# A ring of seven PSUM banks instead of eight in a two-layer recurrent attention kernel

## The chip, the cores and the metric

The kernel runs on one core of one Trainium2 chip. The metric is the time of one execution on the device in microseconds (us). A core has a matrix engine (TensorE, PE in the profile, with its weight loads as PEld), a vector engine (VectorE, DVE), a scalar engine (ScalarE, ACT), a general engine (GpSimd, POOL) and a queue that issues transfers (SyncE, SP). TensorE writes its results into PSUM, which this kernel uses as eight banks of 128 partitions x 512 float32. ACT and DVE read the banks out into SBUF.

## The reference, cut to what matters

There are 16 batch items of 256 tokens x 128 features. Each item passes two layers:

```
xn = layernorm(x)
x  = x + linear_attention_16_heads(xn) * silu(softmax_attention_and_8_experts(xn))   # layer 0
xn = layernorm(x)
x  = x + gated_linear_attention_and_mlp(xn) * silu(8_experts_top1(xn))               # layer 1
```

The part of layer 0 that the change touches most is the causal softmax attention:

```
scores = einsum('bqhd,bkhd->bhqk', q, k) * scale        # 16 heads of 8, 256 x 256
probs  = softmax(where(causal, scores, min))
attn   = einsum('bhqk,bkhd->bqhd', probs, v)
```

All arithmetic that matters here is in float32. The masks are bfloat16.

## The kernel before, in words

An item passes four stages: A (both attentions of layer 0), B (its eight experts), C (attention and MLP of layer 1) and D (its eight experts). The program is a software pipeline over the items, written by hand. `SEGMENTS` (line 34) says which stages run together: AB once (item 0), ABC once (item 1), ABCD in a loop of 14 passes (A, B and C of items 2 to 15, each beside D of the item before), then CD and D. (What exactly runs beside what does not matter here, except that a pass of the loop takes some 170 us and holds 174 uses of a bank.) Items are counted from 0; "item 7" below is the pass that runs stage A of item 7.

Within a pass every engine has its order written out: the expert products of B and D (functions `moe0`, `moe1`) are sown between the steps of A and C so that TensorE has work while ACT and DVE finish a step.

Every result of TensorE is a **use** of a PSUM bank and has a name. `uses_in_order` (line 40) lists the names in the order in which TensorE opens them, and `psum_plan` (line 131) deals the banks out round robin: the i-th use gets bank `i % RING`. Each bank has two semaphores. `fills(use)` raises "full" with the last product of the use, `frees(use)` raises "free" with the last instruction of ACT or DVE that reads it, and before its first product TensorE waits with `emptied(use)`, line by line, until the previous user of the same bank has been read. So TensorE can open a use only when the use `RING` places before it in the list has been read. `read_out` waits for the reading of a named use because its data are needed, whichever bank it has.

The names that matter below, in the order of stage A:

- `num00` to `num13`: eight numerator banks of the linear attention (line 589). Right before them stand the expert uses `h30`, `h31` and `yy2` of stage D (lines 488 and 495), which ACT reads at line 894 and DVE at line 1156.
- `sc0` to `sc11`: twelve banks of scores (mask at line 605, products at 611 or 613), of which DVE takes the row maxima (line 1275). They come as three parts of four banks. `s0` (line 621) stands between `sc3` and `sc4`.
- `mT0`, `mT1`: the maxima transposed (line 627). DVE adds them to q (line 1285).
- `e0` to `e11`: the scores once more, transposed and with the maximum taken off, again three parts of four banks. Part 1 (`e0` to `e3`) and part 3 (`e8` to `e11`) first write a mask (line 634) and then the products (line 637); part 2 (`e4` to `e7`) has products only, for it lies under the diagonal. ACT takes the exponentials (line 944), bank by bank.
- after them the expert step `moe1(6)` (lines 488 and 495), and in item 0 and 1, which have no stage D beside them, the sums at line 650.

In stage C the matter is `tk00` to `tk11` (line 702, read by DVE at line 1371), then `a3`, `b3`, `y2` of an expert, then `d00` to `d11` (mask at line 710, product at 711, read by ACT at line 1005), `te00` to `te11` (line 715) and `tv00` to `tv11` (line 719).

The three parts of e are written like this. All four waits of a part stand ahead of its products, and for part 2, where there is no mask, they all end up before the first product:

```
for part, (kt, t) in enumerate(((0, 0), (0, 1), (1, 1))):
    pe.wait_ge(*read_out(f"mT{t}"))
    uses = [f"e{4 * part + g}" for g in range(NKV)]
    for use in uses:
        pe.wait_ge(*emptied(use))
        if kt == t:
            mm(bank(use), identb[:, :], diag_mask_T, start=True, stop=False)
    for g, use in enumerate(uses):
        rows = slice(32 * g, 32 * g + HD + GR)
        mm(bank(use), kr[rows, kt * P:(kt + 1) * P], qr[rows, :, t * P:(t + 1) * P],
           start=(kt != t), stop=True).then_inc(*fills(use))
```

On ACT the twelve exponentials stand behind the two `rstd` steps of `norms1` (lines 859 and 861), which wait for a chain of DVE instructions that itself starts after line 1285. (In item 0 there is no `norms1` and the exponentials start as soon as their bank is full.)

Of the kernel before, what the change touches and what calls it, by code (L numbers as in the profile page):

```python
# [33 lines left out]
SEGMENTS = [("AB", 1), ("ABC", 1), ("ABCD", B - 2), ("CD", 1), ("D", 1)]  # L34


RING = 8
EB = 4

def uses_in_order(stages):  # L40
# [90 lines left out]
def psum_plan():  # L131

    plans, uses, nxt, total = [], [], 0, [0] * RING
    for stages, times in SEGMENTS:
        plan, n = {}, [0] * RING
        for i, name in enumerate(uses_in_order(stages)):
            b = (nxt + i) % RING
            n[b] += 1
            plan[name] = (b, total[b] + n[b])
        if times == 1:  # L140
            nxt = (nxt + len(plan)) % RING
        plans.append(plan)
        uses.append(n)
        total = [total[b] + n[b] * times for b in range(RING)]
    return plans, uses
# [21 lines left out]
def build(nc, A, out, debug=None):  # L167
# [4 lines left out]
    with ctx:  # L172
# [104 lines left out]
        def sem(name):  # L277
            if name not in sems:
                sems[name] = ctx.enter_context(nc.semaphore(name))
            return sems[name]  # L280

        for b in range(RING):
            sem(f"bank{b}_full"), sem(f"bank{b}_free")
# [1266 lines left out]
```

## Time and profile before

| | |
|---|---|
| median of three runs | 2836.0 us (2833.92 to 2840.38) |
| the profiled execution | 2836.0 us, its span 2834.2 us |
| TensorE | busy 2579.6 us, 91% of the span, 21120 products |
| TensorE weight loads | busy 1942.4 us, 69% |
| VectorE | busy 1508.9 us, 53% |
| ScalarE | busy 1542.2 us, 54% |
| chain that ended last | PE 75%, ACT 9%, DVE 9%, issue 5% |
| granted TensorE clock, mean | 0.941 |
| transfers | 29 GB/s over the span |

The busy time of an engine is the time in which it had an instruction running. The idle time of an engine before an instruction is put down to what released it: an instruction of another engine, or "issue" where nothing in the profile held it. The granted clock is 1.00 where TensorE runs at 2.4 GHz and 0.50 where it runs at 1.2 GHz.

### The profile page before, as it was taken

To read this page: it belongs to the slowest core of one execution; us is meant where nothing else is said; L and a number is where in the kernel's file an instruction comes from. 1 tells how busy PE (TensorE), PEld (TensorE's weight loads), DVE (VectorE), ACT (ScalarE), POOL (GpSimd) and SP (SyncE) were. 2 spreads that over 40 slices of the span, in tenths; PEclk is the share of its full clock that TensorE was granted. 3 is DMA by queue.
4 is the path that set the end of the run, shared out by engine and by line. 5 is a ranking of instruction groups with operands and counts; after the bars stand their busy time and mean duration, and the time that the engine had idled before them with its cause. 6 is when DMAs were issued, how large, how long until landed. Compare 5 with 4: busy or idle time off the path is not lost.

```text
span 2834.2 us, 54269 instructions
## 1 busy us (share of the span) xinstructions
PE 2579.6 (91%) x21120; PEld 1942.4 (69%) x21120; DVE 1508.9 (53%) x3781; ACT 1542.2 (54%) x2721; POOL 76.9 (3%) x40
## 2 busy tenths in 40 slices
PE   4789999999999899999998989899999999999987
PEld 3457757676776767767676676767767777676757
DVE  4355655465554656545466554656545466554533
ACT  1536475474745637475374745637466373745653
POOL 0000000000000000000000000000000000000000
PEclk9789999999999999999999999999999999999989
DMA  4000000100001000010100101001000010001011
GB/s 150 1 32 2 31 34 9 51 7 31 34 24 42 9 24 35 31 34 10 34 24 31 34 24 42 2 31 35 31 34 9 24 34 31 34 17 47 2 62 33
DMA packets 31411, 85.37 MB, mean 30 GB/s; under 512 B 4127, under 2 KB 13351, under 8 KB 30632
## 3 DMA queue, kind: packets, MB, share of 16 engines
q1 hardware_dynamic: 31144, 81.64, 8.4%
q8 instruction: 188, 3.08, 0.4%
q14 instruction: 79, 0.65, 0.1%
HBM read 79.53 MB, written 2.10 MB: 29 GB/s over the span
## 4 chain that ended last, share of the span: by engine, by line
PE 75%; ACT 9%; DVE 9%; issue 5%; SPq 1%; DMA 0%; DVEq 0%; ACTq 0%
PE psum L488 7%; PE psum L495 7%; PE psum L468 4%; PE psum L690 4%; PE psum L550 4%; PE psum L650 3%; PE psum L520 3%; PE psum L475 3%; PE psum L794 2%; PE psum L538 2%; PE psum L741 2%; PE psum L621 2%; PE psum L577 2%; PE psum L558 2%; PE psum L719 2%
## 5 line engine op out<-in xcount | busy, mean ns | idle before, releaser
L894 ACT ACTIVATE gbuf<-psum,cols 128x256 f32<-128x256 f32 x512 | 202.4, 475 | 594.5 <-PE psum L495 578.2
L488 PE MATMUL psum<-x1T_s,ew 128*128 128x256 f32 x1024 | 269.6, 413 | 21.1 <-issue 21.1
L495 PEld LDWEIGHTS psum<-ew,gbuf 128*128 128x128 f32 x2048 | 254.6, 197 | 15.1 <-ACT gbuf L894 8.7
L495 PE MATMUL psum<-ew,gbuf 128*128 128x128 f32 x2048 | 257.7, 280 | 3.7 <-ACT gbuf L894 3.7
L488 PEld LDWEIGHTS psum<-x1T_s,ew 128*128 128x128 f32 x1024 | 200.7, 205 | 86.9 <-issue 61.0
L468 PE MATMUL psum<-hT_s,w13T 128*128 128x256 f32 x1024 | 243.3, 383 | 0.0
L1156 DVE SCALAR_TENSOR_TENSOR acc<-psum,small,acc 128x128 f32<-128x128 f32 x256 | 78.0, 346 | 306.9 <-PE psum L495 306.8
L468 PEld LDWEIGHTS psum<-hT_s,w13T 128*128 128x128 f32 x1024 | 191.4, 192 | 43.7 <-issue 22.0
L880 ACT ACT_TABLE_LOAD x144 | 184.8, 1283 | 2.7
L876 ACT ACT_TABLE_LOAD x128 | 164.2, 1283 | 35.8 <-PE psum L468 34.2
L1131 DVE TENSOR_TENSOR gbuf<-gbuf,psum 128x512 f32<-128x512 f32 x128 | 87.8, 686 | 146.4 <-ACT gbuf L876 146.4
L475 PEld LDWEIGHTS psum<-w2T,gbuf 128*128 128x128 f32 x1024 | 137.8, 199 | 25.7 <-DVE gbuf L1131 20.0
L1275 DVE TENSOR_REDUCE mneg<-psum 128x2 f32<-128x512 f32 (+1 forms) x192 | 117.8, 683 | 62.1 <-PE psum L611 38.2
L475 PE MATMUL psum<-w2T,gbuf 128*128 128x128 f32 x1024 | 144.6, 286 | 6.5 <-DVE gbuf L1131 6.5
L430 POOL TENSOR_TENSOR reg<-reg,qt 128x1024 f32<-128x1024 f32 x32 | 75.2, 2370 | 2697.2 <-DVE cd L1402 2697.2
L876 ACT ACTIVATE gbuf<-psum 128x512 f32<-128x512 f32 x128 | 76.4, 597 | 95.5 <-PE psum L468 94.4
L550 PE MATMUL psum<-wqkv,xT_s 128*128 128x512 f32 x256 | 115.1, 592 | 0.0
L944 ACT ACTIVATE big<-psum 128x512 f32<-128x512 f32 x192 | 97.1, 612 | 30.7 <-PE psum L637 30.7
L690 PE MATMUL psum<-xT_s,lqkvg 128*128 128x256 f32 x512 | 113.2, 379 | 0.0
L859 ACT ACTIVATE small<-small,cols 128x2 f32<-128x2 f32 x80 | 23.7, 296 | 157.1 <-DVE small L1075 125.3
L1135 DVE SCALAR_TENSOR_TENSOR acc<-psum,small,acc 128x128 f32<-128x128 f32 x224 | 78.1, 349 | 58.1 <-PE psum L475 54.1
L690 PEld LDWEIGHTS psum<-xT_s,lqkvg 128*128 128x128 f32 x512 | 96.3, 190 | 13.4 <-issue 1.0
(212 smaller groups left out, 4799.7 us busy)
## 6 DMA issues: line engine op xcount, KB each, us to landing
ew<-in_ew SPq DMA_DIRECT2D x128, 512.0 KB, 3.7
x<-in_x SPq DMA_DIRECT2D x16, 128.0 KB, 2.2
w13T<-in_w13T SPq DMA_DIRECT2D x1, 2048.0 KB
lqkvg<-in_lqkvg SPq DMA_DIRECT2D x1, 2048.0 KB
out<-y SPq DMA_DIRECT2D x16, 128.0 KB, 1.8
wqkv<-in_wqkv SPq DMA_DIRECT2D x1, 1536.0 KB, 6.4
w2T<-in_w2T SPq DMA_DIRECT2D x1, 1024.0 KB
wrope<-in_wrope SPq DMA_DIRECT2D x1, 640.0 KB, 7.5
```

Source lines behind the costliest of these rows:

```text
L468: last = mm(bank(f"{name}{e}")[:, c * N:(c + 1) * N], w13T[:, e, off + c * P:off + (c + 1) * P], hT[:, :], start=True, stop=True)
L475: last = mm(bank(f"y{e - 1}")[:, t * P:(t + 1) * P], g0[:, (e - 1) % 2, c, t * P:(t + 1) * P], w2T[:, e - 1, c, :], start=(c == 0), stop=( ...
L488: last = mm(bank(f"h{e}{j}")[:, a * N:(a + 1) * N], ew[:, e % EB, c * P:(c + 1) * P], x1T[:, :], start=True, stop=True)
L495: last = mm(bank(f"yy{e - 1}")[:, t * P:(t + 1) * P], r1[:, c, t * P:(t + 1) * P], ew[:, (e - 1) % EB, F1 + c * D:F1 + (c + 1) * D], start ...
L550: mm(bank(f"{name}{t}{c}"), xnT[:, t * P:(t + 1) * P], wqkv0[:, off + c * 512:off + (c + 1) * 512], start=True, stop=True).then_inc(*fills ...
L690: last = mm(bank(f"{name}{j}")[:, a * N:(a + 1) * N], lqkvg[:, off + pr * P:off + (pr + 1) * P], zT, start=True, stop=True)
L876: af(g0[:, e % 2, :, :], bank(f"a{e}").rearrange("p (c n) -> p c n", c=2), ACT.Silu).then_inc(*frees(f"a{e}"))
L880: act.preload_act_table_set("natural_log_exp_and_others")
L894: ins = af(r1[:, c, :], bank(f"h{e}{j}")[:, a * N:(a + 1) * N], ACT.Relu, bias=cols[:, 8 + 4 * e + c:9 + 4 * e + c])
L944: af(pT[:, n, :], bank(f"e{n}"), ACT.Exp, scale=float(HD) ** -0.5).then_inc(*frees(f"e{n}"))
L1131: v.tensor_tensor(gs, gs, bank(f"b{e}").rearrange("p (c n) -> p c n", c=2), ALU.mult).then_inc(*frees(f"b{e}"))
L1275: ins = v.tensor_reduce(mneg[:, int(n >= 4), col:col + hs], sc, AX.X, ALU.max, negate=True)
```

## The change

The number of banks dealt out goes from eight to seven. The PSUM tensor keeps its eight banks; the eighth is written by nobody. All else follows from `psum_plan`: the names and their order stay, each gets its bank modulo seven, and every `emptied` wait is for the use seven places before it in the list.

```
-RING = 8
+RING = 7
```

The order of products on TensorE is the same before and after. What differs is which bank each waits for, and with it where a register is set up for a wait. The first place is the e banks, in the loop (bank numbers are of the two plans, `bank4_free` and so on the semaphores that ACT or DVE raise). Before:

```order
L634 MATMUL psum<-cmask,identb 128x512 [waits bank0_free,bank6_free]
L634 MATMUL psum<-cmask,identb 128x512 [waits bank1_free]
L634 MATMUL psum<-cmask,identb 128x512 [waits bank2_free]
L634 MATMUL psum<-cmask,identb 128x512 [waits bank3_free]
L637 MATMUL psum<-qt,kr 128x512 x4
L637 MATMUL psum<-qt,kr 128x512 [waits bank6_free,bank5_free,bank7_free,bank4_free]
L637 MATMUL psum<-qt,kr 128x512 x3
L632 REGISTER_ALU [waits bank7_free]
L634 MATMUL psum<-cmask,identb 128x512 [waits bank0_free]
L634 MATMUL psum<-cmask,identb 128x512 [waits bank1_free]
```

And now:

```order
L634 MATMUL psum<-cmask,identb 128x512 [waits bank4_free,bank2_free]
L634 MATMUL psum<-cmask,identb 128x512 [waits bank5_free]
L634 MATMUL psum<-cmask,identb 128x512 [waits bank6_free]
L634 MATMUL psum<-cmask,identb 128x512 [waits bank0_free]
L637 MATMUL psum<-qt,kr 128x512 x4
L637 MATMUL psum<-qt,kr 128x512 [waits bank3_free,bank2_free,bank4_free,bank1_free]
L637 MATMUL psum<-qt,kr 128x512 x3
L632 REGISTER_ALU [waits bank3_free]
L634 MATMUL psum<-cmask,identb 128x512 [waits bank5_free]
L634 MATMUL psum<-cmask,identb 128x512 [waits bank6_free]
```

Before, `e0` had bank 0, `e7` had bank 7 and `e8` had bank 0 again: the wait for the reading of `e0` stood at the first mask of part 3. Now `e0` has bank 4 and so has `e7`: the wait for the reading of `e0` is among the four ahead of the first product of part 2, and the first mask of part 3 waits for `e1` (bank 5).

The second place is the first decay bank of stage C, in the loop, behind the expert product at line 475. Before:

```order
L475 MATMUL psum<-w2T,gbuf 128x128 x3
L707 ISA
L709 REGISTER_ALU [waits at3_ready]
L710 MATMUL psum<-dmask,identb 128x512 [waits bank2_free]
L711 MATMUL psum<-reg,strict 128x512
```

And now:

```order
L475 MATMUL psum<-w2T,gbuf 128x128 x3
L707 ISA
L710 MATMUL psum<-dmask,identb 128x512 [waits bank6_free,at3_ready]
L711 MATMUL psum<-reg,strict 128x512
```

The mask of `d00` waited for `nq3`, eight places before it, and now waits for `tk00`, seven places before it.

## Rows read from the trace of the kernel before

**Rows 1.** The page: busy engines, and granted clock in 40 slices.

```profile
PE 2579.6 (91%) x21120; PEld 1942.4 (69%) x21120; DVE 1508.9 (53%) x3781; ACT 1542.2 (54%) x2721; POOL 76.9 (3%) x40
...
PEclk9789999999999999999999999999999999999989
```

**Rows 2.** Who waited for whom, whole span: us, times, longest.

```profile
PE psum L634 <- DVE qt L1285: 30.3, 16, 2.0
...
PE psum L634 <- ACT big L944: 17.1, 14, 2.7
```

**Rows 3.** TensorE, e banks, item 7: start, us, engine, line, idle before.

```profile
1209.65 1.04 PE L634 MATMUL psum<-cmask,identb 128*128 128x512 bf16 x4 [2.03 <-DVE qt L1285]
1210.62 3.03 PE L637 MATMUL psum<-qt,kr 12*128 12x512 f32 x16
1215.28 2.07 PE L634 MATMUL psum<-cmask,identb 128*128 128x512 bf16 x4 [1.63 <-ACT big L944]
1217.28 2.09 PE L637 MATMUL psum<-qt,kr 12*128 12x512 f32 x8
1219.30 3.78 PE L488 MATMUL psum<-x1T_s,ew 128*128 128x256 f32 x8
```

**Rows 4.** The same stretch on ScalarE.

```profile
1214.21 0.30 ACT L859 ACTIVATE small<-small,cols 128x2 f32<-128x2 f32 x1 [1.81 <-DVE small L1075]
...
1214.65 4.00 ACT L944 ACTIVATE big<-psum 128x512 f32<-128x512 f32 x8
```

**Rows 5.** TensorE, the same stage of item 13.

```profile
2236.90 3.80 PE L637 MATMUL psum<-qt,kr 12*128 12x512 f32 x16
2240.87 2.07 PE L634 MATMUL psum<-cmask,identb 128*128 128x512 bf16 x4 [0.18 <-ACT big L944]
```

**Rows 6.** The same stage of item 0, TensorE and ScalarE.

```profile
85.42 4.03 ACT L944 ACTIVATE big<-psum 128x512 f32<-128x512 f32 x8 [17.98 <-PE psum L637]
...
87.04 1.89 PE L634 MATMUL psum<-cmask,identb 128*128 128x512 bf16 x4
...
88.85 2.09 PE L637 MATMUL psum<-qt,kr 12*128 12x512 f32 x8
...
90.87 1.08 PE L650 MATMUL psum<-big,v_s 128*32 128x512 f32 x4
```

**Rows 7.** Stretches around it in item 7: length, busy of each engine, PEclk.

```profile
1212.00:1224.00 12.00, 10.37 (x34) 4.99 (x31) 2.21 (x9) 6.84 (x16) 0.00 (x0) 0.50 0.00 0
1226.00:1238.00 12.00, 12.00 (x102) 7.99 (x95) 3.72 (x9) 6.25 (x16) 0.00 (x0) 1.00 0.01 1
```

**Rows 8.** The stretch of item 4 in the same view.

```profile
699.50:709.60 10.10, 8.34 (x30) 3.24 (x23) 2.42 (x12) 6.97 (x16) 0.00 (x0) 0.50 0.00 0
```

**Rows 9.** TensorE after the stage, item 7: expert products.

```profile
1231.11 1.99 PE L488 MATMUL psum<-x1T_s,ew 128*128 128x256 f32 x8
```

**Rows 10.** Timeline around the last four score banks, item 7.

```profile
1201.58 1.04 PE L605 MATMUL psum<-cmask,identb 128*128 128x512 bf16 x4
1201.67 3.08 DVE L1275 TENSOR_REDUCE mneg<-psum 128x2 f32<-128x512 f32 x5 [1.50 <-PE psum L613]
```

**Rows 11.** Timeline around the first decay bank, item 7.

```profile
1269.09 1.28 DVE L1371 COPY big<-psum 128x512 f32<-128x512 f32 x2
...
1269.55 0.38 PE L710 MATMUL psum<-dmask,identb 128*128 128x512 bf16 x1
```

**Rows 12.** Timeline of the CD pass: te banks.

```profile
2755.44 3.60 PE L715 MATMUL psum<-big,strict 128*128 128x512 f32 x8
...
2758.47 2.04 ACT L1005 ACTIVATE pbd<-psum 128x512 f32<-128x512 f32 x4
...
2759.10 2.41 PE L719 MATMUL psum<-lqkvg,xT_s 128*128 128x512 f32 x5
```

**Rows 13.** Timeline around the numerator banks, item 7.

```profile
1184.58 3.75 PE L589 MATMUL psum<-kvb,qt 128*128 128x130 f32 x32
1184.78 1.57 ACT L894 ACTIVATE gbuf<-psum,cols 128x256 f32<-128x256 f32 x4 [5.52 <-PE psum L495]
```

## The prediction

> **What bounds the kernel now.** I read the page first, then the list of waits, then timelines of single passes. The page shows TensorE busy for 91% of the span, ScalarE and VectorE for a little over half, and the granted clock near full nearly everywhere [rows 1]. TensorE is the bound, in a program order that the change leaves alone. So the change costs time exactly where TensorE comes to a use and the use seven places back isn't read yet, although the one eight places back is. It can save none by itself, since a ring of seven asks for everything that a ring of eight asked for, earlier or at the same time.
>
> The list of waits shows where TensorE already waits for a bank: before line 634, 17.1 us for the exponentials of line 944, and before the same line 30.3 us for line 1285 [rows 2]. That is one place in each pass, the twelve e banks. I then followed a whole pass and set, for each of its 174 uses, TensorE's first product against the end of the instruction that reads the use seven back. In three places the margin is negative.
>
> **The e banks.** The timeline of item 7 is to be read like this [rows 3]: four masks from 1209.65, then sixteen product records without a gap, which are part 1 and part 2; then 1.63 us idle, released by ACT's line 944; masks and products of part 3; at 1219.30 the experts. On ACT the eight exponentials of parts 1 and 2 begin only at 1214.65, behind the norm's step, and end at 1218.65, so one comes every 0.49 us and `e0` is free at about 1215.23 [rows 4]. TensorE starts 0.05 us later. Hence two thirds of the work (parts 1 and 2) lie ahead of that release before, and part 3 behind it. With seven banks `e7` shares the bank of `e0`, and all waits of part 2 stand before its first product: part 2 moves behind the release as well.
>
> What lies behind it now, from 1215.28: before, masks paced by ACT and part 3, until 1219.30, 4.02 us [rows 3]. With the change:
> - part 2: two parts take 3.80 us at the lower clock [rows 5], so 1.90;
> - four masks, no longer paced by ACT since `e1` to `e3` are free by then: 88.85 - 87.04 = 1.81 us [rows 6];
> - part 3: 1219.30 - 1217.28 = 2.02 us [rows 3].
>
> The sum is 5.73, so the experts start 1.71 us later. Could the fourth mask wait for `e4`? Part 2 has filled it some 1.1 us after its start; its exponential is fifth in the row on ACT and ends near 1217.2 [rows 4], while that mask comes at 1215.28 + 1.90 + 3 x 0.45 = 1218.5. No.
>
> This takes the lower clock for all of it. The rows bear that out: from 1212 to 1224 the granted clock is 0.50, that is 1.2 GHz, and 1.00 from 1226 [rows 7]; in item 4 it is 0.50 from 699.5 to 709.6 [rows 8]. It falls around the two idle stretches of this place (2.03 and 1.63 us [rows 3]), and of these the second grows from 1.63 to some 3.5 us in one piece. I see nothing in that to make it rise sooner. The bounds: at the full clock throughout, part 2 would be done at 1216.2 and three masks at 1216.9 (four take 0.97 [rows 3]), but the fourth would wait for `e4` until 1217.3, and after half of 2.02 for part 3 the experts would start at 1218.5, 0.8 us earlier than before. At the other end the lower clock also lasts longer into the expert products: the same eight records of line 488 take 3.78 us at the lower clock [rows 3] and 1.99 at the full one [rows 9], so another 1.8 us. I take 1.71, with both ends (-0.8 and +3.5) for the range.
>
> Items 1 to 15 are alike: 15 x 1.71 = 25.6 us. In item 0 no norm stands before the exponentials. The first begins at 85.42 and lasts 0.6, so part 2 may start at 86.07; before, it ran until 87.04 [rows 6]. It now ends at 86.07 + 1.90 = 87.97, 0.93 us later.
>
> No later wait of TensorE swallows this. ACT and DVE take the e banks and everything behind them from TensorE, so the waits further down (all for work on what TensorE made after this point) move with it. SP's transfers are fetched ahead, and SP's and POOL's order is the same.
>
> **The last score bank.** `sc11` (the fourth of the masks that start at 1201.58, 0.22 us apart, so 1202.24) now waits for `sc4`. DVE takes five maxima in 3.08 us from 1201.67, each about 0.68 with the next one's start overlapping [rows 10], so `sc4` is free at 1202.35 and the mask starts at 1202.41: 0.17 us late, in 16 items 2.7 us.
>
> **The first decay bank.** `d00` starts at 1269.55 and now waits for `tk00`, the first of two copies by DVE that take 1.28 us from 1269.09 [rows 11]. It ends at about 1269.77, so the mask comes at 1269.82: 0.27 us, in 15 items 4.1 us. DVE's work behind the copies doesn't wait for `d00`, and ACT reads `d00` much later. In the CD pass `te11`, the last two of eight records that start at 2755.44, waits for the exponential of `d00`. That begins at 2758.47 and takes 0.6; line 719 already waited for it until 2759.10 [rows 12]. The pair for `te11` (a quarter of 3.60, so 0.9 us) moves behind that: 0.9 us, once.
>
> Everything else keeps a margin. The narrowest is among the numerators: `num11` opens 5 x 0.45 us after 1184.58, at 1186.83, and `h31` is free when the four relus that begin at 1184.78 are done, at 1186.35 [rows 13]. That leaves 0.48 us, hence no wait. The register steps move too. One of them stands between the masks of part 3 before, and their four starts still come in 2.0 us, paced by ACT alone [rows 3, 4]; so I put them at 0. At most each new one costs one spacing of masks, 0.22 us, some 0.5 us a pass, and at least nothing.
>
> **The sum.** 25.6 + 0.9 + 2.7 + 4.1 + 0.9 = 34.2 us on the profiled execution of 2836.0 us, which is also the median of the three runs. That makes 2870 us, 1.2% slower.
>
> **The rivals.**
> - *Only the wait moves.* If TensorE's wait for `e0` just moved from part 3 to part 2 and part 2 were as good as free, only the score, decay and `te11` terms would be left: 2.7 + 4.1 + 0.9 = 7.7, 2844 us. For it: the same release ends the wait in both kernels. Against it: in item 13 the idle time before part 3 is 0.18 us, since part 2 (1.9 us) had filled it [rows 5]; that work can't be done in the wait any more. 5%.
> - *The clock costs more.* The single idle stretch of 3.5 us keeps TensorE at 1.2 GHz through the expert products in each item: 1.8 us more, in 14 items 25 us, 2895 us. For it: in item 4 the clock is up again at 709.6, in item 7 not by 1224, 4.7 us after line 488 began, so its end already wanders. Against it: what precedes its rise, the full-size products of lines 488 and 495, starts 1.7 us later and not thinner. The Trainium skill, "TensorE: Matmul & The Clock Gate", section "A second HAM failure mode: psum-queue depth-cycling", describes a kernel that cycles through banks, idles briefly between groups of products and pays for the repeated fall and rise of the clock beyond the idle time itself. By that rule this case would be the likely one; the trace shows one such fall in each pass at this place, with eight banks already. 15%.
> - *Faster.* With the three groups back to back the clock could rise before the experts. Then the e banks give 0.8 us and line 488 another 1.8: 15 x 2.6 = 39 saved, 7.7 paid, 2805 us. It decides if the granted clock is 1.00 before part 3 ends. Against it: 0.50 through the whole of it in both stretches [rows 7, 8]. 3%.
> - *The change does nothing*, since the e banks are held back by something else in the chip: 2836 us, 3%.
>
> **How the numbers follow.** The forecast, three places at the lower clock, has 74%. Within it the clock may end a little sooner or later in each item (up to 1 us on average, 15 us in all). The range of 2848 to 2893 leaves out the lower rivals (11%) and about half of the dearer clock. A difference under 0.2% (5.7 us) can't be told from none. Slower by more: 74 + 15 + most of the first rival, 0.93. The same: 0.04. Faster: 0.03.
>
> **What would show it.** In the changed profile the sixteen records of line 637 fall apart into eight and eight, with an idle stretch of about 3.5 us before the second eight, released by ACT line 944 (less where the lower clock has stretched part 1), and the 1.63 us before line 634 are gone. From the release to line 488 it takes 5.7 us instead of 4.0. Line 605 waits for line 1275 by 0.17 us and line 710 for line 1371 by 0.27. The idle time of TensorE for line 944 rises from 17.1 us to some 40, and its wait for line 1285 stays at 30. The forecast is wrong if the pass is not 2.2 us longer, if the extra idle time stands at other lines, or if the mean clock moves by more than 0.01 from 0.941.

## The result, and the profile after

| | before | after |
|---|---|---|
| median of the runs | 2838.2 us (2833.9 to 2842.3, 4 runs) | 2883.4 us (2880.7 to 2885.6, 4 runs) |
| ratio | | 1.016, 95% interval 1.014 to 1.0178 |
| profiled execution, span | 2836.0, 2834.2 us | 2885.05, 2883.3 us |
| TensorE busy | 2579.6 us | 2600.4 us |
| mean granted clock | 0.941 | 0.932 |

The kernel became 1.6% slower. The profiled execution grew by 49.05 us. The forecast was 34.2 us slower, at 2870 us, and the range held the time. The missing bank costs where it was said to, but nearly a third of the price was missing (15 of 49 us).

The page after, same rows as [rows 1]:

```profile
PE 2600.4 (90%) x21120; PEld 1952.1 (68%) x21120; DVE 1507.1 (52%) x3781; ACT 1542.9 (54%) x2721; POOL 77.0 (3%) x40
...
PEclk9789989999999999989999998999989999998998
```

TensorE has the same 21120 products and is busy 20.8 us longer; the other 28 of the 49 us are new idle time. The busy time is not all a price of the clock: 10 us of it stand at line 637 (87.3 us before, 97.3 after, rows below), where part 2 no longer overlaps part 1 and part 1 fills some of the wait at the lower clock. That belongs to the e banks. The other engines have the same busy time as before.

The list of waits after (who waited for whom; us, times, longest), to be read against [rows 2]:

```profile
PE psum L637 <- ACT big L944: 37.8, 16, 3.3
...
PE psum L634 <- DVE qt L1285: 31.2, 16, 2.1
...
PE psum L605 <- DVE qt L1269: 4.1, 14, 0.3
PE psum L710 <- DVE big L1371: 3.0, 15, 0.2
...
PE psum L715 <- ACT pbd L1005: 0.9, 1, 0.9
```

The wait for the exponentials has moved from line 634 to line 637 and from 17.1 to 37.8 us. Line 710 waits for line 1371, and line 715 for the exponential of `d00`: both are new, and no other pair is. Two old waits grew a little: line 605 for line 1269 (3.0 us before, 4.1 after) and line 475 for line 1131 (6.5 and 8.9). The second is made up by the products between the e banks and it, which became as much shorter.

TensorE at the e banks of item 7 after, to be read against [rows 3] (start, us, engine, line, idle before):

```profile
1229.14 1.66 PE L634 MATMUL psum<-cmask,identb 128*128 128x512 bf16 x4 [2.09 <-DVE qt L1285]
1230.73 2.09 PE L637 MATMUL psum<-qt,kr 12*128 12x512 f32 x8
1234.85 2.09 PE L637 MATMUL psum<-qt,kr 12*128 12x512 f32 x8 [2.03 <-ACT big L944]
1236.88 1.89 PE L634 MATMUL psum<-cmask,identb 128*128 128x512 bf16 x4
1238.69 2.09 PE L637 MATMUL psum<-qt,kr 12*128 12x512 f32 x8
1240.71 3.78 PE L488 MATMUL psum<-x1T_s,ew 128*128 128x256 f32 x8
```

ScalarE in the same stretch, against [rows 4]:

```profile
1234.02 0.20 ACT L861 ACTIVATE small<-small 128x2 f32<-128x2 f32 x1
1234.13 2.04 ACT L944 ACTIVATE big<-psum 128x512 f32<-128x512 f32 x4
1236.93 2.06 ACT L944 ACTIVATE big<-psum 128x512 f32<-128x512 f32 x4 [0.76 <-PE psum L637]
```

The sixteen records of line 637 have fallen into eight and eight. Part 2 begins 0.72 us after ACT's first exponential began, and the idle time ahead of part 3 is gone. From the release (1234.85) to line 488 (1240.71) it now takes 5.86 us: 2.03 for part 2, 1.81 for the masks, 2.02 for part 3. Before it was 4.02. ACT, which ran eight exponentials in a row before, now has a gap of 0.76 us after four, because it waits for part 2.

**Where the rest went.** I set the start of every group of TensorE's instructions in one pass against the same group before, as a mean over items 2 to 14. A pass has grown from 170.83 to 174.08 us, by 3.25. Of this 1.92 stand at the e banks, 0.36 at the first decay bank, 0.19 at the last score bank, about 0.2 in three steps of 0.07, and most of what is left at lines 794 and 816, where no wait has changed. The groups by line before (products, busy us, mean ns of one, idle before and its releaser):

```profile
L637 PE MATMUL psum<-qt,kr 12*128 12x512 f32 x384 | 87.3, 1032 | 0.0
...
L794 PE MATMUL psum<-lwo,reg 128*128 128x128 f32 x512 | 69.5, 301 | 31.1 <-ACT reg L1019 31.1
...
L816 PE MATMUL psum<-xT_s,lw 128*128 128x256 f32 x128 | 46.6, 527 | 10.3 <-DVE xT_s L1443 10.3
```

And after:

```profile
L488 PE MATMUL psum<-x1T_s,ew 128*128 128x256 f32 x1024 | 270.2, 413 | 21.5 <-issue 21.5
...
L637 PE MATMUL psum<-qt,kr 12*128 12x512 f32 x384 | 97.3, 1101 | 37.8 <-ACT big L944 37.8
...
L794 PE MATMUL psum<-lwo,reg 128*128 128x128 f32 x512 | 76.1, 319 | 30.8 <-ACT reg L1019 30.8
...
L816 PE MATMUL psum<-xT_s,lw 128*128 128x256 f32 x128 | 48.4, 544 | 10.8 <-DVE xT_s L1443 10.8
```

Line 794 is 6.6 us dearer over 16 items with the same idle time ahead of it. Two of its groups in the trace after, in the passes of items 6 and 7, show how: the first took 5.46 us for its 32 products, the other 3.84. The stretches of these two (us, busy by engine, granted clock):

```profile
1150.20:1155.60 5.40, 5.34 (x33) 5.32 (x34) 0.00 (x0) 1.29 (x2) 0.00 (x0) 0.68 0.00 0
1326.40:1330.10 3.70, 3.69 (x33) 3.67 (x34) 0.00 (x0) 1.26 (x1) 0.00 (x0) 1.00 0.00 0
```

A group hit by the lower clock costs 1.6 us more. It hit 5 of 16 groups before and 9 of 16 after: 4 x 1.6 = 6.4 us. Why it hits one pass and not the next, none of these rows shows.

The sum of the profiled execution then stands as: e banks 15 x 1.92 = 28.8, item 0 1.1, decay bank 15 x 0.36 = 5.4, score bank 16 x 0.19 = 3.0, `te11` 0.9, small steps 15 x 0.2 = 3.0, line 794 6.6: 48.8 of 49.05 us. With line 816 (1.8) it would be 50.6, so the count closes to within 2 us. All of it is for one trace of each kernel. The terms without the two lines make 42.2 us; the medians lie 45.2 us apart and not 49, so between typical runs the surplus of the clock is nearer 3 us than 8.

### The profile page after: what moved, and what is told of

Read it like the earlier page. It is cut to its first block, busy times and chain, and to the rows that moved or that the text cites. A ratio compares the mean times of both kernels' runs of the same rounds, so it can differ in the third digit from the quotient of the medians.

```text
span 2883.3 us, 54394 instructions
## 1 busy us (share of the span) xinstructions
PE 2600.4 (90%) x21120; PEld 1952.1 (68%) x21120; DVE 1507.1 (52%) x3781; ACT 1542.9 (54%) x2721; POOL 77.0 (3%) x40
## 4 chain that ended last, share of the span: by engine, by line
PE 72%; DVE 10%; ACT 8%; issue 8%; SPq 1%; DVEq 0%; DMA 0%; ACTq 0%
PE psum L488 7%; PE psum L495 7%; PE psum L690 4%; PE psum L550 4%; PE psum L468 3%; PE psum L650 3%; PE psum L794 3%; PE psum L520 3%; PE psum L637 2%; PE psum L538 2%; PE psum L741 2%; PE psum L621 2%; PE psum L475 2%; PE psum L577 2%; PE psum L558 2%
## 5 line engine op out<-in xcount | busy, mean ns | idle before, releaser
L488 PE MATMUL psum<-x1T_s,ew 128*128 128x256 f32 x1024 | 270.2, 413 | 21.5 <-issue 21.5
L637 PE MATMUL psum<-qt,kr 12*128 12x512 f32 x384 | 97.3, 1101 | 37.8 <-ACT big L944 37.8
```

The lines of the kernel that those rows point to most:

```text
L488: last = mm(bank(f"h{e}{j}")[:, a * N:(a + 1) * N], ew[:, e % EB, c * P:(c + 1) * P], x1T[:, :], start=True, stop=True)
```

## The experiments

All run on the same kind of chip, each beside the kernel before. A ratio is always that to the kernel before on the same chip.

### The e bank alone taken out, and alone put in

The first gives `e7` the idle eighth bank and leaves the other 173 uses of a pass in a ring of seven:

```
-RING = 8
+RING = 7
+BANKS = 8
+APART = ("e7",)
...
+            if name in APART:
+                b = RING
+            else:
+                b = (nxt + i) % RING
+                i += 1
```

> Seven banks in the ring, as in the changed kernel, but e7 alone has the idle eighth bank, so part 2 of the e banks no longer waits for the reading of e0. Theory (three places, nearly all of it at the e banks): the e stage is as before (4.0 us from the release of e0 to line 488); what is left is 0.2 us at line 605, 0.3 us at line 710 in each pass and 0.9 once, about 8 us, so 2846 us and a ratio of 1.002 to 1.005. Rival (a ring of seven is short in many places, and the e banks are only where it shows): most of the 45 us stays, ratio 1.010 or more. Rival (the clock: any longer pass shifts the stretches at the lower clock): 8 us plus up to 11 more, ratio 1.003 to 1.007, with the surplus at lines 794 and 816.

Measured: 2860.4 us (8 runs), ratio 1.0074 (1.0045 to 1.0103). In its trace the e banks look as before, 9.65 us from the first mask to the experts; the decay bank has its 0.36 us and the score bank its 0.19. So somewhat over half of the slowdown is undone by one name in another bank. But 20 us are left, where the waits that are left come to some 9 and the first theory had 8: the runs go from 2849.6 us at a mean clock of 0.941 (the one traced) to 2874.7 at 0.932.

The second keeps eight banks and adds only the wait for `e0`:

```
+                    if part == 1:
+                        pe.wait_ge(*read_out("e0"))
```

> Eight banks as before, with one wait added: TensorE waits for the reading of e0 before part 2 of the e banks. Theory: this alone makes the e stage of the changed kernel, 5.9 us from the release to line 488 instead of 4.0, so 15 x 1.9 + 1.1 = 30 us, ratio 1.0105, and with the clock's surplus of the changed kernel (11 us, if it comes from the longer pass) up to 1.0145. Rival (many places): under 8 us here, ratio below 1.003.

Measured: 2886.8 us (6 runs), ratio 1.0166 (1.0133 to 1.0199), which is the whole of the slowdown without one other wait of the seven banks. Its timeline at the e banks:

```profile
1226.33 2.09 PE L639 MATMUL psum<-qt,kr 12*128 12x512 f32 x8
1230.25 2.09 PE L639 MATMUL psum<-qt,kr 12*128 12x512 f32 x8 [1.83 <-ACT big L946]
```

And its groups of the two later lines (two lines further down in this kernel):

```profile
L796 PE MATMUL psum<-lwo,reg 128*128 128x128 f32 x512 | 79.3, 328 | 30.8 <-ACT reg L1021 30.8
...
L818 PE MATMUL psum<-xT_s,lw 128*128 128x256 f32 x128 | 55.3, 606 | 10.4 <-DVE xT_s L1445 10.4
```

The e banks give 15 x 1.83 = 27 us and item 0 one more; these two lines give 9.8 and 8.7 us. The two experiments don't add up: 1.6% alone put in, 0.9% alone taken out. What makes the difference goes with the clock, 0.926 here, 0.932 after, 0.941 before. It is a term of its own, and it doesn't come in proportion to the waits.

### Is it one wait, or the way the four are written?

In the changed kernel all four waits of part 2 stand ahead of its first product. Only `e7` needs the bank of `e0`. Here each wait stands ahead of its own product:

```
-                        pe.wait_ge(*emptied(use))
+                        if kt != t:
+                            pe.wait_ge(*emptied(use))
```

(the old line stays for the parts with masks; the new ones stand in the loop of the products)

> Seven banks, but each wait of part 2 of the e banks stands right ahead of its own product, so e4 to e6 go ahead and only e7 waits for the reading of e0. Theory (what costs is that all of part 2 moves behind the release, because its four waits stand before its first product): from the release to line 488 it takes 4.3 to 4.9 us instead of 5.9, so 15 to 24 us of the 45 come back, ratio 1.006 to 1.011. Rival (the four products of a part run side by side and end together, so e7 alone costs as much as all four): 5.9 us as before, ratio 1.016.

Measured: 2888.8 us, ratio 1.0178 (1.0152 to 1.0203). No gain in the time. The timeline:

```profile
1237.38 5.87 PE L639 MATMUL psum<-qt,kr 12*128 12x512 f32 x16
1243.18 1.89 PE L634 MATMUL psum<-cmask,identb 128*128 128x512 bf16 x4
```

From the first mask to the experts it takes 11.39 us a pass here and 11.57 with the changed kernel, so 0.18 us is gained. Three of the four products of part 2 are sent early, and nothing is won: ACT's first exponential starts at 1240.55, `e0` is free some 0.6 us later, and the last product alone then takes from 1241.18 to the mask at 1243.18, 2.00 us, where the four together take 2.03. All four have 12 rows each, in row groups of their own, and part 1 shows the same from the other side: in item 0 of the kernel before its products start at 83.31 and the first exponential, with nothing else to wait for, at 85.42 [rows 6], 2.1 us later. The Trainium skill, "TensorEngine Tiling (Array Packing)", section "Key Properties", says that different tiles can execute their loads and products in parallel. By that rule one late product of four costs what all four cost, and the trace agrees (2.00 us against 2.03).

### The exponentials ahead of the norm's step

The wait for `e0` is long because ACT first does `norms1`. If it does the exponentials first, `e0` should be free early, and the seventh bank cheap. The same edit with eight and with seven banks:

```
                 moe1(5)
-                norms1()
                 for n in range(12):
                     act.wait_ge(*filled(f"e{n}"))
                     af(pT[:, n, :], bank(f"e{n}"), ACT.Exp, scale=float(HD) ** -0.5).then_inc(*frees(f"e{n}"))
+                norms1()
```

> Eight banks; on ACT the norm's two steps stand behind the twelve exponentials instead of ahead of them. Theory (the release of e0 is late because ACT is held by the norm's chain, and the idle time before line 634 and with it the lower clock hang on that): the second idle stretch of 1.6 us goes, line 488 comes at least 2.6 us earlier in each of 15 items (39 us, ratio 0.986); if the clock then also stays at 1.00 through the e banks and the experts, up to 7 us an item, ratio 0.965. Rival (the norm's chain is what matters further down, at the zT transposes): the gain is given back there, with a wait before line 454 for xn1 or xr1, ratio above 0.995.

> The same order on ACT with seven banks. Theory: with the exponentials starting as soon as their bank is full, part 2 waits for e0 by some 0.4 us only, so the price of the seventh bank falls from 45 us to between 8 and 20 us against the same order with eight banks. Rival (the ring of seven itself is short there, whoever is late): the price stays at 30 us or more.

Measured: 2817.1 us, ratio 0.9927 (0.99 to 0.9953), and 2868.8 us, ratio 1.0092 (1.0061 to 1.0123). With eight banks there is a gain, about half of the 1.4% expected: 1.35 us a pass at the e banks and not 2.6, and nothing is given back further down. With seven the bank still costs 1.65%, or 52 us, where I had expected 8 to 20. With eight banks:

```profile
1201.48 2.79 PE L637 MATMUL psum<-qt,kr 12*128 12x512 f32 x16
...
1202.63 4.03 ACT L943 ACTIVATE big<-psum 128x512 f32<-128x512 f32 x8 [2.69 <-PE psum L637]
```

And with seven:

```profile
1224.77 2.09 PE L637 MATMUL psum<-qt,kr 12*128 12x512 f32 x8
1227.62 2.09 PE L637 MATMUL psum<-qt,kr 12*128 12x512 f32 x8 [0.76 <-ACT big L943]
```

I had taken `e0` to be full after the first of the four products. It is full with the other three (above), so the shortest wait is one exponential and its handing over, 0.76 us. From the first product to the masks of part 3 it takes 2.72 us with eight banks in this item and 4.87 with seven, of which the wait is 0.76; with seven the lower clock begins before part 1.

Over items 2 to 14 the way from the first mask to the experts is 8.30 us with eight banks and 9.93 with seven, so the e banks cost 1.63 us a pass in this order, hardly less than the 1.92 in the old one. The decay bank has its 0.36 and the score bank its 0.19 again. A large part of the rest is clock: line 794 was at the lower clock in 3 of 16 groups with eight banks and in 12 with seven, 66.3 us busy against 81.0, and line 816 took 44.0 against 55.0. These two lines hold 26 of the 58 us between the two traces.

### A longer pass without a wait

Is the surplus of the later lines a consequence of new idle time? Here 8 (or 2) more masks are written into `d00` ahead of its own, with eight banks. They are overwritten by its own mask: they are work and no idle time.

```
+                        for _ in range(8 if (t, c) == (0, 0) else 0):
+                            mm(bank(f"d{t}{c}"), identb[:, :], dmask[:, :, :], start=True, stop=True)
```

> The same with eight more masks, 1.73 us in each of 15 passes, 26 us, as much as the e banks cost in the changed kernel but without idle time. Theory (any longer pass shifts the low stretches): 26 us and a surplus at lines 794 and 816 like the changed kernel's (0.6 us a pass, 9 us), ratio 1.0125. Rival (the surplus needs the longer idle time at the e banks): 26 us and no surplus, ratio 1.009.

> Eight banks, with the mask of d00 written two times more (work that TensorE does without a wait, 0.43 us in each of 15 passes, 6.5 us). Theory (the surplus over the waits comes from where the stretches at the lower clock fall, which any longer pass shifts): 6.5 us in the profile at line 710 and a change of several us of either sign at lines 488, 794, 816 and 823. Rival (the clock follows only idle time): 6.5 us and nothing else, ratio 1.0023.

Measured with 8: 2877.2 us, ratio 1.0144 (1.0118 to 1.0171), clock 0.935. With 2: 2855.2 us (2842.7 to 2861.7, 7 runs), ratio 1.0058 (1.0032 to 1.0083), clock 0.943 in the profiled run. The groups of the added masks and of the old line 794 with 8:

```profile
L796 PE MATMUL psum<-lwo,reg 128*128 128x128 f32 x512 | 83.7, 340 | 31.1 <-ACT reg L1021 31.1
...
L711 PE MATMUL psum<-dmask,identb 128*128 128x512 bf16 x128 | 30.2, 379 | 0.0
```

The pads take 1.73 us a pass (1108.98 to 1110.71 in the trace, 28 us in all), and the median is 41 us longer (the traced run 38). 14.2 us of it stand at line 796, which was at the lower clock in 14 of 16 groups instead of 5, with the same 31.1 us of idle time ahead of it as before and nothing new in front. So the surplus of the clock can come without any new wait. It is no rule that a longer pass brings it: with six banks (next section) a pass is some 7 us longer than before, and line 794 was at the lower clock in only 4 of 16 groups, 67.9 us busy. What decides it stays open. With 2 pads (some 7 us of work) the runs lie between 7 and 26 us above the median of the kernel before, the fastest at a mean clock of 0.943 and the slowest at 0.935: at this size it is the clock, not the work, that decides what is measured.

### Six banks

```
-RING = 8
+RING = 6
```

> RING = 6 in the kernel before. Theory A (each wait costs what its reader lets through): part 2 of the e banks now also holds e1's bank (e6 and e7 on the banks of e0 and e1), so all of part 2 moves behind the second exponential instead of the first: 0.49 us more a pass than with seven, 7 us; the last score banks and the numerators get waits of some tenths of a us each and the decay banks one more copy (0.6 us). Together 1.5 to 2.5 us a pass beyond seven banks, 2905 to 2925 us. Rival B (the dose is linear in banks, 45 us each): 2930 us or a little less. Rival C (the first bank took all, the second costs only the one exponential): 2890 us. In the trace the wait of the second eight records of line 637 for line 944 should rise from 2.4 to about 2.9 us a pass in A and C.

Measured: 2950.1 us, ratio 1.0395 (1.0377 to 1.0413). Two banks less cost 112 us, the second one more than the first, and more than any of the three theories had. Its waits:

```profile
PE psum L637 <- ACT big L944: 58.8, 16, 4.2
...
PE psum L475 <- DVE big L1371: 16.4, 15, 1.1
...
PE psum L773 <- DVE st L1413: 10.6, 15, 0.7
...
PE psum L605 <- DVE mneg L1275: 7.0, 32, 0.2
```

At the e banks the pass is 0.55 us longer than with seven (12.12 against 11.57 us from mask to experts), as expected for one more exponential. The surprise is the breadth: line 475 waits for a copy of `tk` and line 773 for line 1413, neither of which I had priced. With seven banks one place decided. With six, lines 475, 773 and 605 add 34 us of waits of their own.

### An order in which TensorE waits for nothing there

At the e banks TensorE arrives idle (2.0 us, for the maxima) and idles again, and the clock is low for most of the way through, which takes 9.65 us a pass. With the exponentials first, I put half of an expert step of stage D (`yy4`) between `mT0` and `mT1` and its sum on DVE behind the maxima:

```
-                moe1(5)
+                moe1(5, 0)
                 for t in range(NT):
                     pe.wait_ge(*read_out(f"sc{8 * t + 3}"))
                     pe.wait_ge(*emptied(f"mT{t}"))
                     tr(bank(f"mT{t}")[:, 0:P], mneg[:, t, :]).then_inc(*fills(f"mT{t}"))
+                    if t == 0:
+                        moe1(5, 1)
```

> Eight banks, the exponentials ahead of the norm's two steps on ACT, and the second half of the expert step (yy4) between the two transposes mT0 and mT1 on TensorE, with VectorE's sum for it behind the masks' line 1285. Theory (TensorE idles 2.0 us before the first e mask since VectorE reads mT0 late, and this idle time makes the clock fall): the idle time falls under 0.6 us, part 1 starts 1.5 us earlier, the clock stays at 1.00 through the e banks and the experts in most passes, 4 to 6 us a pass less than the kernel before, ratio 0.970 to 0.978. Rival (the clock falls there for the thin products of line 637 and not for the idle time): about 3 us a pass, ratio 0.983 or more, clock 0.50 as before.

> The faster order with eight banks (expert products between mT0 and mT1, the twelve exponentials ahead of the norm's step, 2738.4 us) once more with RING = 7. There the clock is full when the e banks come: part 1 (masks from 1166.37, products until about 1168.6) is followed by part 2 without a gap, and part 3 too. Theory A (the price is the release of e0, as long as the products need to fill the four banks of part 1 side by side, plus one exponential of 0.5 to 0.6 us, and what the clock adds): at the full clock part 1 takes 1.0 us and the exponential 0.5, so the wait ahead of part 2 is some 0.6 us, in 16 items 10 us, with d00 and sc11 (0.36 + 0.19 a pass) 8 us more: 2756 us; if the wait brings the low clock back at this place, up to 30 us more, 2785. Rival B (the seventh bank costs the same 45 to 50 us in any order, as it did in the first two orders): 2785 to 2790 us. Rival C: with TensorE hardly waiting, nothing: 2738 to 2745 us.

Measured with eight banks: 2738.4 us (2732.5 to 2742.7), ratio 0.9655 (0.963 to 0.968), clock 0.968. It beats both kernels, by 3.5% and 5.0%. Its timeline at item 7:

```profile
1166.37 1.04 PE L640 MATMUL psum<-cmask,identb 128*128 128x512 bf16 x4 [0.39 <-DVE qt L1290]
1167.34 2.30 PE L643 MATMUL psum<-qt,kr 12*128 12x512 f32 x16
1169.57 1.43 PE L640 MATMUL psum<-cmask,identb 128*128 128x512 bf16 x4
1170.93 1.14 PE L643 MATMUL psum<-qt,kr 12*128 12x512 f32 x8
1172.01 1.99 PE L492 MATMUL psum<-x1T_s,ew 128*128 128x256 f32 x8
```

5.64 us from the first mask to the experts, the idle time before it 0.39 instead of 2.03, the experts at full clock: 4.0 + 1.6 + 1.6 = 7.2 us a pass, and the pass went from 170.83 to 163.72. The granted clock is 1.00 through the e banks in all of items 2 to 15, with the same thin products of line 637. So the rival, by which the thin products bring the clock down, fell: what went was the idle time around them.

With seven banks the same order takes 2813.5 us, ratio 0.9908 (0.9875 to 0.9941): 75 us for one bank (2.5% of the kernel before), more than any theory had. Two of its items, next to each other, show it. The timeline of items 9 and 10 from part 2 on:

```profile
1548.27 1.14 PE L643 MATMUL psum<-qt,kr 12*128 12x512 f32 x8 [0.76 <-ACT big L949]
1549.34 1.19 PE L640 MATMUL psum<-cmask,identb 128*128 128x512 bf16 x4
...
1551.53 1.99 PE L492 MATMUL psum<-x1T_s,ew 128*128 128x256 f32 x8
...
1711.37 2.09 PE L643 MATMUL psum<-qt,kr 12*128 12x512 f32 x8 [0.76 <-ACT big L949]
1713.39 1.89 PE L640 MATMUL psum<-cmask,identb 128*128 128x512 bf16 x4
...
1717.23 3.78 PE L492 MATMUL psum<-x1T_s,ew 128*128 128x256 f32 x8
```

And the stretches of both (busy by engine, then granted clock):

```profile
1545.00:1557.00 12.00, 10.81 (x76) 5.41 (x78) 4.21 (x19) 8.53 (x21) 0.00 (x0) 1.00 0.01 2
1707.70:1719.70 12.00, 10.79 (x38) 4.14 (x39) 2.62 (x11) 7.88 (x18) 0.00 (x0) 0.64 0.00 1
```

The same wait, 0.76 us, in both. In item 9 the clock stays up. In item 10 it falls: from the start of part 2 to line 492 it takes 5.86 us instead of 3.26, and line 492 itself 3.78 instead of 1.99 (3.58 and 1.83 from start to start), 4.4 us in all. It fell at this place in 11 of the 13 full passes (items 2 to 14). The waiting itself is small: in item 9 the way from the first mask to the experts is 6.90 us instead of 5.64 and the idle time before it 0.2 us less, 1.1 us, and the decay and the score bank add 0.55 as before. So of 75 us some 25 are waits (15 x 1.65) and some 50 the clock. Theory A named both terms and had the first at 18 us and the second at 30 at most.

What brings the clock down, the wait for `e0` or the others, of which the nearest is 0.34 us of a mask of part 1 for an expert's bank? The same two edits as at the start, in this order:

> The order with the expert products between mT0 and mT1 and eight banks (2738.4 us), with one more wait ahead of part 2, for the reading of e0. With seven banks that order took 2813.5 us, 75 more; its trace shows 0.76 us of idle time ahead of part 2 in every item, a mask of part 1 that waits 0.34 us for an expert's bank, and a granted clock that falls at this place in 10 of the 13 full passes, and stays at 1.00 in items 9 and 11. Theory A (the short wait for e0 is what lets the clock fall): the idle time of 0.7 to 0.8 us is there in each item, directly 0.8 x 16 = 12 us, and the clock falls at this place in most passes, some 4 us each: 2785 to 2805 us, mean clock about 0.953. Rival B (the clock falls because of the masks' wait and the other seven-bank waits together): 2750 to 2755 us and a mean clock of 0.965 to 0.968, with the clock at 1.00 through the e banks.

> The same order with seven banks in the ring, and e7 alone on the eighth, so that part 2 doesn't wait for e0 but all other waits of seven banks are there (a mask of part 1 for an expert's bank 0.34 us, the first decay bank, the last score bank). Theory A (the wait for e0 brings the clock down): directly 0.34 + 0.36 + 0.19 = 0.9 us a pass, 14 us, and the clock stays up at the e banks: 2750 to 2760 us. Rival B (the masks' wait does it, or the waits together): 2785 to 2805 us, with the clock at 0.50 through part 3 in most passes.

Measured: 2755.9 us, ratio 0.9706 (0.9666 to 0.9746), clock 0.961, and 2742.1 us, ratio 0.9671 (0.9631 to 0.971), clock 0.972. The waits of the first at the products, and of the second at the masks:

```profile
PE psum L645 <- ACT big L951: 9.3, 14, 0.7
```

```profile
PE psum L646 <- ACT gbuf L906: 4.8, 14, 0.3
```

With the wait for `e0` alone the clock fell there in 3 of 13 passes, with the other waits alone in none. The wait for `e0` alone costs 17 us, all the others without it 4 us (which runs from 2737 to 2755 us do not tell from nothing), together 75. So neither A nor B held: it takes the wait for `e0` and something of the rest in the same pass. That the masks' 0.34 us, a few microseconds ahead, is that something is the nearest guess and is not shown; the waits at the score and decay banks were there too.

## Why the prediction was right, and what it missed

**What bounds the kernel.** Held. TensorE in an unchanged order, new cost only where its next use comes before the reading of the use seven back. The trace after has such waits at the e banks, the decay bank and `te11`; the one of the score bank is seen in the start of its mask alone. There are no others.

**The e banks: 1.71 us forecast, 1.92 measured.** The mechanism is as told: part 2 behind the release, masks no longer paced (1.81, measured 1.81), part 3 at 2.02. Two things are in the miss. Part 2 by itself takes 2.03 us and not the 1.90 that half of the sixteen records of [rows 5] gave: cut off from part 1 it no longer overlaps its end. The other 0.08 us lies ahead of the release. The wait put in alone gives 1.83. 15 x 0.21 = 3.2 us. Item 0: 0.93 forecast, 1.14 measured.

**The idle time.** Forecast "some 3.5 us, less where the lower clock has stretched part 1" and 40 us in the list; measured 2.03 us in item 7, up to 3.3, and 37.8 us. In item 7 the clock fell during the masks (1.66 us instead of the 1.04 of [rows 3]) and part 1 filled part of the wait.

**The bounds.** "At the full clock throughout, 0.8 us earlier" didn't happen: the eight records of line 637 take 2.09 us on both sides of the wait, as part 3 did before at the lower clock [rows 3, 7]. That it could happen is shown by the seven-bank order with the experts in between, in items 9 and 11.

**The decay bank: 0.27 forecast, 0.36 measured.** The step that failed is the handing over. I set the mask 0.05 us after the copy's end, as at the release of `e0`. In the trace after, DVE's four copies start at 1290.46 and take 2.47 us, so the first ends near 1291.1, and the mask starts at 1291.29. 15 x 0.09 = 1.4 us. The score bank had 0.17 and took 0.19; `te11` had 0.9 and took 0.9.

**The register steps, put at 0.** Three steps of a pass became some 0.07 us longer, among them the idle time before the first mask (2.09 instead of 2.03): 0.2 us a pass, 3 us in all, inside the bound of 0.5. That registers are the reason is not shown.

**The clock, taken as moving with the work.** This is the step that failed by most: 6.6 us at line 794, 1.8 at line 816. I wrote that nothing would make the clock rise sooner at the e banks and stopped there, and priced its being dearer only through line 488. Line 488 stayed (269.6 to 270.2 us). The surplus came 100 us further down the pass at line 794, in 9 groups instead of 5, where the code and the waits had not changed. The rival *The clock costs more* was right that the clock adds to the wait and wrong in the place and the size (25 us forecast, some 8 measured). The pads showed that it doesn't need an idle stretch: 28 us of plain work brought 14 us at line 796.

In this kernel the clock is the smaller part of the price, 8 of 49 us in the traces. With the wait for `e0` alone put in it was 18 of 48, and in the order that had kept its clock at the e banks it is the larger part, some 50 of 75. The rule cited in the prediction (the Trainium skill, "TensorE: Matmul & The Clock Gate", "A second HAM failure mode: psum-queue depth-cycling": short idle times between groups of products cost more than themselves through the falls of the clock) is borne out by the order with the experts in between, where some 25 us of waits brought some 50 us of clock. In the kernel of the forecast the surplus stood elsewhere, and plain work brought it too.

**The other rivals.** *Only the wait moves* (2844) fell: the part behind the release takes its full time. *Faster* and *nothing* fell too. The 15 us that the forecast lacked are then e banks 3.2 and 0.2, decay bank 1.4, score bank 0.3, small steps 3.0, clock 6.6. Of my three conditions for being wrong, one came true, the pass being 3.25 us longer and not 2.2; the mean clock moved by 0.009, just inside the 0.01, which for a forecast that had it unchanged was too wide a bound: in runs of the kernel before, 0.01 of the mean clock goes with 28 us (last section), and 15 were missing. That the range held the time owes something to luck: its room for a dearer clock was meant for the e banks and line 488, and the surplus stood at line 794.

## What to carry to other kernels

Price a missing buffer by what stands behind the release of the bank that now has to be free: the whole part that was ahead of it, at the clock that it runs at, and nothing for the reading itself. Count a group of products that fill side by side as one: its first bank is full when its last is, so a wait for the first costs the group.

Then add a term for the clock, and for each stage ask whether it keeps the full clock now. Where it was low already, the clock added between a fifth and three quarters to what the waits cost, by the traces of three pairs. Where it was still full, 1.65 us of waits a pass cost 5 us, three times that; the same bank was worth 45 us in the old order and 75 us in one that was 100 us faster. Filling TensorE's waits with work of another stage was worth more here than the bank.

## What the runs showed of the hardware that I had not expected

- The same 32 full-size products took 3.84 or 5.46 us at the same place in the same program, behind the same 1.9 us of idle time. Which it was differed from item to item. The kernel before has 5 of the dear ones in 16 items, the changed kernel 9, the one with 1.73 us of plain products more in a pass 14, and the one with six banks 4.
- The runs of one kernel spread with this. The kernel before took 2831 us at a mean clock of 0.943 and 2859 us at 0.933 in runs beside the experiments. For differences below 1% the mean clock of each run belongs beside its time.
- A wait of 0.76 us a pass cost 17 us by itself and all other waits of the seven banks 4 us, but 75 us together: the clock fell at the e banks in 3, none and 11 of 13 passes.
- One 12-row product sent 2 us after its three sisters took as long as all four.
